# Three small variance formulas per tile and the epsilon terms of x, computed by GpSimd instead of VectorE

**Profiler page.** One profiled execution on the slowest core, in us unless ns is written; L12 is line 12 of the kernel. 1 busy time (PEld: TensorE's weight loads), 2 busy tenths in 40 slices (PEclk: granted clock), 3 DMA queues, 4 the chain that ended last, 5 costly groups with the idle time before them and its releaser, 6 DMA issues.

```text
span 302.5 us, 5589 instructions
## 1 busy us (share of the span) xinstructions
PE 249.6 (83%) x1852; PEld 230.2 (76%) x1852; DVE 219.0 (72%) x671; ACT 181.9 (60%) x460; POOL 155.9 (52%) x164
## 2 busy tenths in 40 slices
PE   3999995879999999999611123999999999999980
PEld 3789884758898898899501022999999999999970
DVE  0597998499999888897577776246977879777430
ACT  1558657425564664666567602377879888889630
POOL 5421411588788877864379912325354543433422
PEclk9999999999999999999955555799999999999997
DMA  7999000001711111122286631113568586713113
GB/s 207 338 349 369 10 2 0 0 0 22 295 53 54 38 56 48 37 70 72 86 297 187 231 139 37 35 38 35 189 161 299 101 274 185 187 38 36 17 20 35
DMA packets 17104, 35.12 MB, mean 116 GB/s; under 512 B 2866, under 2 KB 12466, under 8 KB 14900
## 3 DMA queue, kind: packets, MB, share of 16 engines
q1 hardware_dynamic: 14004, 30.57, 29.6%
q0 software_dynamic: 3072, 4.20, 8.5%
HBM read 28.46 MB, written 6.29 MB: 115 GB/s over the span
## 4 chain that ended last, share of the span: by engine, by line
PE 64%; DVE 19%; issue 5%; ACT 3%; DMA 3%; SPq 2%; POOL 2%; DVEq 0%; POOLq 0%; ACTq 0%
PE bank L570 9%; PE bank L684 5%; PE bank L685 5%; PE bank L686 5%; PE attended L553 5%; PE bank L667 4%; PE bank L669 4%; PE bank L668 4%; DVE hits L943 3%; PE bank L561 2%; PE bank L621 2%; PE bank L544 2%; PE bank L535 2%; PE bank L537 2%; PE bank L536 2%
## 5 line engine op out<-in xcount | busy, mean ns | idle before, releaser
L1381 POOL DMA_INDIRECT out_dram<-ys,idx x16 | 27.8, 1737 | 38.0 <-ACT ys L1269 35.9
L1060 DVE TENSOR_TENSOR hm_lo<-hm,hm_hi 128x512 fp32r<-128x512 f32 x32 | 22.0, 691 | 25.2 <-ACT hm_hi L1260 23.5
L1369 POOL DMA_INDIRECT xe<-xn_rows,idx x16 | 18.7, 1169 | 38.0 <-PE attended L649 15.6
L684 PE MATMUL bank<-w_lo,hm_hi 128*128 128x256 f32 x128 | 37.5, 293 | 0.5 <-DVE hm_lo L1060 0.5
L685 PE MATMUL bank<-w_hi,hm_hi 128*128 128x256 f32 x128 | 36.2, 283 | 0.0
L686 PE MATMUL bank<-w_hi,hm_lo 128*128 128x256 f32 x128 | 36.2, 283 | 0.0
L1178 ACT ACTIVATE qT<-bank 128x512 f32<-128x512 f32 x16 | 9.6, 597 | 34.6 <-PE bank L544 34.6
L570 PE MATMUL bank<-wo,oT 128*128 128x256 f32 x128 | 30.3, 380 | 0.0
L667 PE MATMUL bank<-xeT_lo,w_hi 128*128 128x256 f32 x96 | 27.5, 286 | 0.0
L668 PE MATMUL bank<-xeT_hi,w_hi 128*128 128x256 f32 x96 | 27.4, 285 | 0.0
L669 PE MATMUL bank<-xeT_hi,w_lo 128*128 128x256 f32 x96 | 27.3, 285 | 0.0
(11 more groups left out here) (207 smaller groups left out, 819.7 us busy)
## 6 DMA issues: line engine op xcount, KB each, us to landing
w<-in_w1T_dram SPq DMA_DIRECT2D x4, 1024.0 KB, 5.0
w<-in_w2T_dram SPq DMA_DIRECT2D x4, 1024.0 KB, 7.0
w_odd<-in_w1T_dram SPq DMA_DIRECT2D x4, 1024.0 KB, 5.0
w_odd<-in_w2T_dram SPq DMA_DIRECT2D x4, 1024.0 KB, 6.1
w<-in_xT_dram SPq DMA_DIRECT2D x4, 512.0 KB, 8.2
xs<-in_x_dram SPq DMA_DIRECT2D x4, 512.0 KB, 9.0
out_dram<-x SPq DMA_DIRECT2D x16, 128.0 KB, 1.7
xn_rows<-xn SPq DMA_DIRECT2D x16, 128.0 KB, 1.7
```

Of the source, the lines that this page charges most:

```text
L684: pe.matmul(Y[s][:, 0:H], hm_hi[:, f, col], w2_lo[:, p, f, :], start=(f == 0), stop=False)
L1060: dve.tensor_tensor(hm_lo[:, 2 * g:2 * g + 2, :], hm[:, 2 * g:2 * g + 2, :], hm_hi[:, 2 * g:2 * g + 2, :].bitcast(F32), ALU.subtract).then ...
L1381: pool.indirect_dma_start(out_rows, bass.IndirectOffsetOnAxis(ap=idx[:, e, s:s + 1].bitcast(U32), axis=0), ys[:, p, s, :], None, compute_o ...
```

**Timings so far.**

| what | us |
|---|---|
| time, median of 3 runs | 306.33 (305.68 to 306.77) |
| time of the profiled execution | 304.63 |
| its span | 302.5 |
| PE busy | 249.6 (83% of the span) |
| DVE busy | 219.0 (72%) |
| ACT busy | 181.9 (60%) |
| POOL busy | 155.9 (52%) |

**Reference program.**

```python
# cross attention
q = layer_norm(_layernorm(x) @ Wq, ln_q_g, ln_q_b)     # var of q, rsqrt(var + EPS)
q = softmax(q per head) * 8.0
out = einsum(q, ctx)                                   # ctx = k^T v, k softmaxed over the context
out = layer_norm(out, ln_out_g, ln_out_b)              # var of out, rsqrt(var + EPS)
x = x + out @ Wout
# experts, on the layer norm of the new x
h = _layernorm(x)                                      # var of x, / sqrt(var + eps)
xn = h * rsqrt(mean(h * h) + EPS) * norm_weight
probs = softmax(xn @ router_w.T + router_b)
gates, idx = top_k(probs.T, 256)                       # per expert
ye = gelu(xn[idx] @ fc1_w + fc1_b) @ fc2_w + fc2_b
out = scatter_add(ye * gates) / gate_sums
x = x + out
```

**Patch.** Four kinds of small instructions move from the program of VectorE to that of GpSimd. The variance of the queries (128x1, once a tile), that of the attended values (128x1, once a tile) and that of the new x (128x1, once a tile) are each computed by GpSimd right ahead of its power of the same tile; the query variance becomes a tensor_scalar whose second scalar is the epsilon term, read from SBUF. The epsilon terms (128x2, once for two tiles) are made by GpSimd too, the first five ahead of the pipeline, the last three in steps 6, 8 and 10. A new semaphore counts the variances of x. The formulas and their inputs are the same.

```diff
         s_xb = sem("s_xb")
         s_x1 = sem("s_x1")
         s_x1stat = sem("s_x1stat")
+        s_x1var = sem("s_x1var")
         s_r1 = sem("s_r1")
         s_xn = sem("s_xn")
         s_x1st = sem2("s_x1st")
...
                 for t in range(2 * b, 2 * b + 2):
                     dve.wait_ge(s_xstat, t + 1)
                     dve.bn_aggr(mvx[:, t, :], statx[:, t, :]).then_inc(s_xaggr, 1)
-                dve.wait_ge(s_xaggr, 2 * b + 2)
-                dve.tensor_scalar(epsx[:, 2 * b:2 * b + 2, :], mvx[:, 2 * b:2 * b + 2, 1:2], EPS, EPS, ALU.add, ALU.mult)\
-                   .then_inc(s_eps, 1)
 
             def k_max(b, p, r):
                 dve.wait_ge(s_k, b + 1)
...
             heads = "q (h d) -> q h d"
 
 
-            def q_var(t, p, r):
-
-
-                dve.wait_ge(s_sq, t + 1)
-                dve.wait_ge(s_eps, r + 1)
-                dve.scalar_tensor_tensor(out=varq[:, p, :], in0=sumsq[:, p, :], scalar=1.0 / INNER,
-                                         in1=epsx[:, t, :], op0=ALU.mult, op1=ALU.add).then_inc(s_var, 1)
-
             def q_norm(t, p, r):
                 dve.wait_ge(s_rq, t + 1)
                 at_least(dve, s_qT, t - 1)
...
                 dve.wait_ge(s_os, t + 1)
                 dve.tensor_scalar(nomean[:, p, :], osum[:, p, 0:1], osum[:, p, 1:2], -1.0 / INNER, ALU.add, ALU.mult)                   .then_inc(s_omean, 1)
 
-            def o_var(t, p, r):
-                dve.wait_ge(s_osq, t + 1)
-                dve.tensor_scalar(varo[:, p, :], osq[:, p, :], 1.0 / INNER, EPS, ALU.mult, ALU.add).then_inc(s_ovar, 1)
-
             def residual(t, p, r):
                 dve.wait_ge(s_w, t + 1)
                 dve.wait_ge(s_ro, t + 1)
...
                 dve.bn_stats(stat1[:, p, :], x1[:, p, :]).then_inc(s_x1stat, 1)
 
             def x1_aggr(t, p, r):
-                wait_apart(dve, s_x1stat, 3 * t + 1, s_pass_dve)
+                wait_apart(dve, s_x1stat, 2 * t + 1, s_pass_dve)
                 dve.bn_aggr(mv1[:, p, :], stat1[:, p, :]).then_inc(s_x1stat, 1)
-
-            def x1_var(t, p, r):
-                dve.wait_ge(s_x1stat, 3 * t + 2)
-
-                dve.tensor_scalar(var1[:, p, :], mv1[:, p, 1:2], 1.0 + EPS, EPS * EPS, ALU.mult, ALU.add)\
-                   .then_inc(s_x1stat, 1)
 
             def take_logits(t, p, r):
                 dve.wait_ge(s_lg, t + 1)
...
 
             dve.wait_ge(s_late, 16 * len(late))
             dve.wait_ge(s_const, CONSTS)
-            steps(NT, [(5, residual), (6, take_logits), (5, x1_stats), (0, q_var), (5, x1_aggr), (3, q_rec), (4, o_var),
-                       (3, o_scale), (1, q_max), (3, o_mean), (5, x1_var), (0, q_norm), (1, q_sub)],
+            steps(NT, [(5, residual), (6, take_logits), (5, x1_stats), (5, x1_aggr), (3, q_rec),
+                       (3, o_scale), (1, q_max), (3, o_mean), (0, q_norm), (1, q_sub)],
                   {1: centre_output, 4: lambda: x_stats(5), 6: lambda: x_stats(6), 8: lambda: x_stats(7), NT: lay_table})
 
 
...
             pool.tensor_scalar(minus[:], const[:, 2, :], -0.5, None, ALU.mult).then_inc(s_const, 1)
             pool.tensor_copy(slotcol[:], slots[:, 0:P].unsqueeze(2).to_broadcast([P, P, NT])).then_inc(s_const, 1)
 
+            def x_eps(b):
+                pool.wait_ge(s_xaggr, 2 * b + 2)
+                pool.tensor_scalar(epsx[:, 2 * b:2 * b + 2, :], mvx[:, 2 * b:2 * b + 2, 1:2], EPS, EPS, ALU.add, ALU.mult)\
+                    .then_inc(s_eps, 1)
+
             def q_root(t, p, r):
+
+
+                pool.wait_ge(s_sq, t + 1)
+                pool.wait_ge(s_eps, r + 1)
+                pool.tensor_scalar(varq[:, p, :], sumsq[:, p, :], 1.0 / INNER, epsx[:, t, :], ALU.mult, ALU.add)\
+                    .then_inc(s_var, 1)
                 pool.wait_ge(s_var, t + 1)
                 pool.tensor_tensor(rq[:, p, :], varq[:, p, :], mhalf[:, 0:1], ALU.pow).then_inc(s_rq, 1)
 
...
                 pool.tensor_tensor(zq[:, p, :], zq[:, p, :], bq[:], ALU.add).then_inc(s_zb, 1)
 
             def o_root(t, p, r):
+                pool.wait_ge(s_osq, t + 1)
+                pool.tensor_scalar(varo[:, p, :], osq[:, p, :], 1.0 / INNER, EPS, ALU.mult, ALU.add).then_inc(s_ovar, 1)
                 pool.wait_ge(s_ovar, t + 1)
                 pool.tensor_tensor(ro[:, p, :], varo[:, p, :], mhalf[:, 0:1], ALU.pow).then_inc(s_ro, 1)
 
...
                                    bout[:].unsqueeze(1).to_broadcast([P, 2, H]), ALU.add).then_inc(s_xb, 1)
 
             def x1_root(t, p, r):
-                pool.wait_ge(s_x1stat, 3 * (t + 1))
+                pool.wait_ge(s_x1stat, 2 * (t + 1))
+
+                pool.tensor_scalar(var1[:, p, :], mv1[:, p, 1:2], 1.0 + EPS, EPS * EPS, ALU.mult, ALU.add)\
+                    .then_inc(s_x1var, 1)
+                pool.wait_ge(s_x1var, t + 1)
                 pool.tensor_tensor(r1[:, p, :], var1[:, p, :], mhalf[:, 0:1], ALU.pow).then_inc(s_r1, 1)
                 wait_apart(pool, s_r1, 2 * t + 1, s_pass_pool)
                 pool.tensor_scalar(nm1[:, p, :], mv1[:, p, 0:1], r1[:, p, :], -1.0, ALU.mult, ALU.mult)\
...
 
             x_low(0)
             wq_low()
-            for b in range(1, 4):
+            x_low(1)
+            for b in range(2, 4):
+                x_eps(b - 2)
                 x_low(b)
             pool.wait_ge(s_late, 16 * len(late))
             pool.wait_ge(s_prep, PREP_BOUT)
+            for b in range(2, 5):
+                x_eps(b)
             steps(NT, [(1, q_bias), (4, o_root), (0, q_root), (5, x1_root)],
                   {0: lambda: x_low(4), 1: lambda: (x_low(5), x_bias(0)), 3: lambda: x_low(6),
-                   4: lambda: (x_low(7), x_bias(1)), 6: lambda: x_bias(2), 8: lambda: x_bias(3), 9: lambda: x_bias(4),
-                   10: lambda: x_bias(5), 12: lambda: x_bias(6), 13: lambda: x_bias(7)})
+                   4: lambda: (x_low(7), x_bias(1)), 6: lambda: (x_bias(2), x_eps(5)), 8: lambda: (x_bias(3), x_eps(6)), 9: lambda: x_bias(4),
+                   10: lambda: (x_bias(5), x_eps(7)), 12: lambda: x_bias(6), 13: lambda: x_bias(7)})
 
             xn_rows = xn_dram.rearrange("b n h -> (b n) h")
             out_rows = out.rearrange("b n h -> (b n) h")
```

**Predicted.** The prediction took TensorE to bound the pipeline of 16 tiles, with GpSimd overrunning its pace after the change: 6 us from 75 to 125 us plus 0.5 ahead, +6.5 us, giving 312.8 us, with 8 chances in 10 for 307.5 to 317.

**Effect.** Change in run time: -1.3%.

The changed kernel takes 302.14 us (median of 4 executions, 301.66 to 302.59) against 306.25 us (305.68 to 306.77, 4 executions) for the kernel before: ratio 0.9866, 95% interval 0.9842 to 0.989. It is faster by 4.1 us, where 312.8 us was forecast.

What follows compares the result with a forecast made beforehand.

Steps and rivals of the forecast that it cites:

- its earliest term: Pipeline start, 56 to 75 us: GpSimd's 17.09 us plus some 4 x 1.5 exceeds 19 us by 4, mostly given back.
- the price of GpSimd's small instructions: GpSimd in each pipeline tile: 0.59 + 0.45 + 0.45 + 0.2, about 1.7 us more a tile.
- GpSimd's overrun in the middle of the pipeline: Nine tiles from 75 to 125 us: GpSimd needs 40.8 + 9 x 1.7 = 56 us for 50, 6 us over.
- its start: Pipeline from 56 to 75 us: VectorE's relief and saved handoffs give back all but half a microsecond, +0.5 us.
- the free 1.0 us: GpSimd's free time in the pipeline, (25 - 20.4) / 4.5, about 1.0 us a tile, part of it lost in waits.
- TensorE bounds the pipeline: Pipeline of 16 tiles: TensorE sets the pace, busy all of 75 to 125 us, about 5.55 us a tile.
- freeing VectorE there shortens nothing: Pipeline: VectorE freed of some 0.64 us a tile plus a few tenths, no gain where TensorE is the bound.
- all behind the pipeline shifts with it: Search and experts need all tiles, so start later by the +6.5 us; nothing behind gives it back.
- The opposite case named in the prediction: Small constant operations near 0.1 us, GpSimd within TensorE's pace, pipeline start shorter: about 304.5 us; faster by over 0.3%: 0.12.

**Why the prediction was wrong.**

The forecast was 312.8 us, 6.5 us slower; measured was 302.14 us, 4.1 us faster.

**Main cause.** The kernel got faster because the epsilon instruction left VectorE in the preparation of keys and values, a loop whose pace VectorE sets (busy 4.84 of the 5.09 us of a round, and alone on the chain of work there). There, three rounds in a row, this instruction on two numbers per partition took 1.28 us because it was held by a GpSimd subtraction (1.28 us) that began 0.03 us ahead of it; the next one, with GpSimd idle, took 0.17 us. Without it a round takes 4.19 us instead of 5.09, and the pipeline of the tiles starts 2.6 us earlier. With the epsilon alone moved the kernel took 301.84 us against 306.66, ratio 0.9838 (0.9809 to 0.9866); with only the variances moved 307.49 us, ratio 1.0004 (0.9964 to 1.0044); and with the epsilon left on VectorE, but split into two instructions on one number each, which were not held (0.22 us for both), 302.79 us. So the held instruction brings the whole gain; the shorter rounds that follow from it are 2.6 us of the 4.1, and how the rest comes about is in part open (below).

The Trainium skill has the rule on the page "SBUF — State Buffer", section "Who interferes with whom": a VectorE instruction in a two-port mode, which tensor_scalar can enter, and a GpSimd instruction exclude each other: whoever issues first has the shared ports for the whole instruction, and the other is blocked. By the same section a VectorE instruction with two inputs from SBUF contends with a GpSimd instruction that reads SBUF. The trace agrees, both for the tensor_scalar of 128x2 and for the 128x4 minimum with two SBUF inputs, which ended within 0.03 and 0.02 us of the subtraction. The Trainium skill's page "VectorE: DVE Perf Modes", section "What auto-detection actually checks", has it as a condition of the two-port mode that the outermost dimensions larger than one of source and destination are both even or equal. The 128x2 form has such a dimension, of size 2, and was held; the 128x1 form has none and was not, which fits. Which mode the chip took is not in the trace.

**The step that missed the gain: where the change acts.** The prediction took the pipeline of 16 tiles for the only place; its earliest term begins at 56 us. But five of the eight epsilon instructions run ahead of it. The row of this line over the whole kernel before, not over the pipeline alone, would have shown it: 169 ns at least, 651 in the middle, 1282 at most, for an instruction on two numbers:

```profile
L768 DVE TENSOR_SCALAR epsx<-mvx x8: 169/651/1282, 31.7 to 95.4; 128x2 f32<-128x2 f32 x8
```

**The step that made the loss: the price of GpSimd's small instructions.** Of the 6.5 us forecast, 6 were GpSimd's overrun in the middle of the pipeline and 0.5 its start. The price was taken as 594 ns with a scalar from SBUF and an estimated 450 ns with constants, 1.7 us a tile. Measured were 264 and 190 ns: 0.26 + 0.19 + 0.19 + 0.1 = 0.74 us a tile, below the free 1.0 us that the prediction itself had worked out. The 594 ns was the mean of an instruction that was itself held. Its row in the trace of the kernel before (min/median/max ns):

```profile
L1339 POOL TENSOR_SCALAR nm<-mv,r x16: 264/662/798, 79.1 to 150.0; 128x1 f32<-128x1 f32 x16
```

One of them, at 99.54 us, is this:

```profile
99.54 0.66 POOL L1339 TENSOR_SCALAR nm<-mv,r 128x1 f32<-128x1 f32 x1
```

beside VectorE's subtraction with two inputs from SBUF:

```profile
99.39 0.68 DVE L845 TENSOR_TENSOR zq<-zq,nqmax 128x512 f32<-128x512 f32 x1
```

They end at 100.20 and 100.07 us. The least, 264 ns, is the price, and the query variance, a tensor_scalar with a scalar from SBUF that is new on GpSimd in the changed kernel, took 261 to 266 ns in all its 16 cases; 662 is price and wait. With 264 ns the sum would have left GpSimd inside TensorE's pace. In the two stretches from 75 to 125 us of the changed kernel it was busy 22.23 and 22.62 of 25 us, and TensorE 25.00 of 25 in both. In all, moving the variances made the pipeline some 0.6 us longer, not 6.5; where in the pipeline is not shown.

**What was right.** TensorE bounds the pipeline, and freeing VectorE there shortens nothing: from the first query matmul to the last projection it is 94.3 us before, 94.3 with the epsilon alone moved, 94.9 with all moved. (With the variances alone moved it is 96.1 us, in an execution whose clock was at 1.2 GHz for 3 us of it.) Also that all behind the pipeline shifts with it: from the last projection to the end it is 155.0 us before and after. The opposite case named in the prediction, small operations with constants near 0.1 us and a time of 304.5 us, came nearer to the price, 0.19 us, and had the sign; but it put the gain into the start of the pipeline, by way of the query variance, which is not where it was made.

**What stays open.** The shorter rounds, with the minimum held in place of the epsilon, account for 2.6 us, near the 2.3 us between the quickest executions of both kernels (303.92 and 301.66 us) and the 2.0 us between the spans of the two traces. The medians are 4.1 us apart, since the kernel before is mostly slower than its quickest execution by 2 to 3 us and the changed one isn't. The record ties this to the granted clock: the 8 later executions of the kernel before with a mean clock of 0.922 to 0.927, which is what all four of the changed kernel had, took 304.6 us in the median, 2.5 us above 302.14; the 41 with 0.907 to 0.918 took 306.8 us. So at a like clock the distance is about that of the rounds, and the rest goes together with the clock, which is no proof that the clock causes it. The mean alone doesn't say what it costs: with the epsilon alone moved one execution took 301.93 us at 0.916, and with it split one took 302.63 us at 0.916, in whose profile the clock is 1.00 to 147 us and falls only then, where TensorE is busy 1.90 of the 5 us from 145 to 150.

Where the clock falls in the slower executions, and why, is not shown. One profile, of the kernel with only the variances moved, has a granted clock of 0.50 (1.2 GHz) from about 54 to 57 us, behind a stretch in which TensorE waited 2.04 and 0.79 us for the last keys. The kernel before waits 2.06 us there and the changed one 0.56 us; but the profiles of the kernel before, with the same wait, show no such fall. Filling the wait with matmuls brought the kernel before from 306.48 to 304.91 us, but the changed one from 302.14 to 303.97.

**What to carry to other kernels.**

Look for every place where a moved instruction runs, also ahead of the stage that one has in mind, and compare its longest with its shortest duration: an instruction on one or two numbers that takes over a microsecond waits for something, and its place in the order, its form or its engine may be worth more than its work. Price a new instruction by the least duration of one of the same form, not by the mean, when two engines can hold each other. And before moving such an instruction, try the form that isn't held: here the split in two kept it on VectorE and brought the kernel to 302.79 us, against 301.84 with the instruction moved.

**What the runs showed of the hardware.**

- GpSimd's tensor_scalar takes 190 ns on 128x1 and 191 ns on 128x2 with constants, and 264 ns on 128x1 with a scalar from SBUF; its power on 128x1 takes 548 ns.
- VectorE's tensor_scalar of 128x2 fp32 in SBUF was held for 1.28 us by a GpSimd subtraction of 128x512, in three rounds (0.17 us with GpSimd idle); the same formula on 128x1 was not held at all (143 to 155 ns in 16 instructions, six of them beside such a subtraction). A 128x4 tensor_tensor with two SBUF inputs went from 0.16 to 0.58 us behind it, and a maximum out of PSUM stayed at 0.66 us.
- The wait goes both ways: GpSimd's 128x1 tensor_scalar with a scalar from SBUF took 264 ns at least and up to 798 ns; one that took 0.66 us ran beside a VectorE subtraction with two inputs from SBUF.
- In one profiled execution the granted clock fell to 0.50 (1.2 GHz) for 3 us at the start of the pipeline, and the query matmuls followed each other at 0.43 us instead of 0.23.
- In 49 executions of the kernel before, those with a mean granted clock of 0.922 or more took at most 305.33 us, and those with 0.918 or less at least 305.88 us.
